# Bias attention: weighing in odd cycles only, a ring of 16 probability tiles, and the next block's maxima from cycle 4

**Profiler page.** One profiled execution on the slowest core, in us unless ns is written; L12 is line 12 of the kernel. 1 busy time (PEld: TensorE's weight loads), 2 busy tenths in 40 slices (PEclk: granted clock), 3 DMA queues, 4 the chain that ended last, 5 costly groups with the idle time before them and its releaser, 6 DMA issues. The chain is left out here.

```text
span 8523.7 us, 125863 instructions
## 1 busy us (share of the span) xinstructions
PE 7632.1 (90%) x41908; PEld 5495.3 (64%) x41908; DVE 6548.0 (77%) x7404; ACT 4581.3 (54%) x12756; POOL 6071.8 (71%) x3149
## 2 busy tenths in 40 slices
PE   6999999999996759999999999967999998888798
PEld 3444444444442348888888888835868778788775
DVE  5677676677674769999999999876878638999734
ACT  3445544545542457777777777513656614454404
POOL 1767766767772569999999999803868808999705
PEclk7999999999998769999999999978999989888888
DMA  6222222222212564444444444352000000000000
GB/s 173 45 57 49 52 52 57 52 50 49 49 37 113 211 209 109 103 107 108 108 107 107 104 109 109 99 231 81 25 22 23 33 37 21 1 1 1 22 9 21
DMA packets 517245, 628.66 MB, mean 74 GB/s; under 512 B 284104, under 2 KB 320464, under 8 KB 508816
## 3 DMA queue, kind: packets, MB, share of 16 engines
q1 hardware_dynamic: 516624, 620.94, 26.9%
HBM read 413.32 MB, written 173.81 MB: 69 GB/s over the span
## 5 line engine op out<-in xcount | busy, mean ns | idle before, releaser
L1684 POOL TENSOR_TENSOR m_c_h<-m_h,m_c 128x2048 f32<-128x2048 f32 x520 | 2341.4, 4578 | 44.9 <-DVE m_h L1671 44.8
L1671 DVE TENSOR_TENSOR_SCAN m_h<-m_decay,m_ps_x 128x1024 f32<-128x1024 f32 x1040 | 2272.1, 2263 | 89.8 <-issue 59.2
L1584 PE MATMUL m_ps_y<-m_c_h,m_ident 128*128 128x256 f32 x8320 | 1981.2, 381 | 2.2 <-POOL m_c_h L1684 2.2
L1002 DVE TENSOR_REDUCE l_max_by_cell<-l_ps_all 128x32 f32<-128x512 f32 x2048 | 1321.5, 685 | 725.5 <-PE l_ps_all L792 718.8
L930 ACT ACTIVATE l_probs<-l_ps_all 128x512 f32<-128x512 f32 x2048 | 1077.2, 602 | 1224.1 <-PE l_ps_all L828 1223.3
L1584 PEld LDWEIGHTS m_ps_y<-m_c_h,m_ident 128*128 128x128 f32 x8320 | 1511.6, 190 | 175.1 <-POOL m_c_h L1684 4.5
L987 POOL TENSOR_TENSOR l_probs_added<-l_probs 128x512 f32<-128x512 f32 x704 | 902.9, 1282 | 670.1 <-ACT l_probs L930 666.2
L2698 POOL TENSOR_TENSOR s_late<-s_late,s_products 128x1024 f32<-128x1024 f32 x352 | 857.8, 2478 | 307.7 <-ACT s_products L2680 307.7
L2238 POOL TENSOR_TENSOR l_probs_low<-l_probs,l_probs_high 128x512 fp32r<-128x512 f32 x512 | 663.2, 1305 | 540.4 <-ACT l_probs_high L2221 530.3
L1608 ACT ACTIVATE m_b_diagonals<-m_steps,m_b_rows 128x32 fp32r<-128x32 f32 x4160 | 966.8, 306 | 3.2 <-DMA m_b_rows<-b_t 3.1
L2649 PE MATMUL s_ps_all<-s_m_parts,s_bins_high 128*128 128x256 f32 x4096 | 803.3, 298 | 155.8 <-DVE s_acc L2739 150.3
(11 more groups left out here) (390 smaller groups left out, 11672.6 us busy)
## 6 DMA issues: line engine op xcount, KB each, us to landing
m_delta_u<-du_t SPq DMA_DIRECT2D x1040, 128.0 KB, 3.6
m_c<-c_windows SPq DMA_DIRECT2D x130, 512.0 KB, 4.2
l_queries<-q_parts SPq DMA_DIRECT2D x192, 256.0 KB, 4.7
du_t<-m_delta_u_high SPq DMA_DIRECT2D x128, 256.0 KB, 3.0
du_t<-m_delta_u_low SPq DMA_DIRECT2D x128, 256.0 KB, 3.0
ys<-m_y SPq DMA_DIRECT2D x256, 126.0 KB, 4.8
m_direction<-ys SPq DMA_DIRECT2D x12, 2048.0 KB, 14.3
l_q_parts<-q_parts SPq DMA_DIRECT2D x32, 512.0 KB, 8.4
```

The source lines that it names most:

```text
L1002: dve.tensor_reduce(dst, src, AX.X, ALU.max).then_inc(max_taken, 1)
L1584: ins = pe.matmul(y_ps[:, group % 2, 0:DIRS * SPAN].rearrange("p (d t) -> p d t", d=DIRS), ident[:, :], ch[:, group % CH, :, n, :], start= ...
L1671: dve.tensor_tensor_scan(h[:, u % H, :], decay[:, pair % 2, ct, k % 2, :, :].rearrange("p n t -> p (n t)"), x_ps[:, u % X, :], 0.0, ALU.mu ...
L1684: pool.tensor_tensor(ch[:, group % CH, 2 * pair % DIRS:2 * pair % DIRS + 2, :, :].rearrange("p d n t -> p d (n t)"), h[:, 2 * pair % H:2 * ...
```

**Timings so far.**

- time, median of 3: 8542.6 us (8539.28 to 8546.05)
- the profiled execution: 8525.73 us, span 8523.7 us
- TensorE matmuls busy in the span: 7632.1 us (90%)
- VectorE / ScalarE / GpSimd busy in the span: 6548.0 / 4581.3 / 6071.8 us
- from 600 to 900 us, in the attention: matmuls: 281.18 us of 300, granted clock 0.99
- the same stretch: VectorE / ScalarE / GpSimd: 211.54 / 150.88 / 210.91 us

**Reference program.**

```python
# q, k, v: (B, heads, 4096, 32), after group norm and one projection
pos = relative_position_bias(q by row and column, pos_emb_h, pos_emb_w)   # (B, heads, 4096, 4096)
scores = einsum('bnqd,bnkd->bnqk', q, k) / sqrt(32) + pos
attn = softmax(scores, axis=-1)
out = einsum('bnqk,bnkd->bnqd', attn, v)
```

**Change tried.** Groups of three tiles were weighed in every cycle, one or two at a time; after the change they are weighed only in cycles 1, 3, 5 and 7: three groups in cycles 1, 3 and 5, two in cycle 7 (the three of cycle 1 belong to the block before). The ring of probability tiles grows from 14 to 16. The next block's reduction of maxima begins in cycle 4, not 5 (with 16 units of the block after next, not 12, in the cycles from there on), and with it the turn, the shift of the row bias and the fold come one cycle earlier; the jobs move from cycles 1 and 3 to 0 and 2. The turn of the bias moves from cycle 4 to 3, and in its cycle from ahead of the scores to behind them.

```diff
     EACH = 3
     GATHERED = -(-KT // EACH)
     ADDS = KT - GATHERED
-    SLOTS, SUM_SLOTS, HELD = 14, 4, 3
-    EARLY, EARLY_FROM = 12, 5
+    SLOTS, SUM_SLOTS = 16, 4
+    EARLY, EARLY_FROM = 16, 4
     MAX0, OUT, TURNED = 4, 6, 7
-    JOBS, JOB_AT = 2 * NTB, (1, 3)
-    TURN_BIAS_AT, TURN_AT, SHIFT_AT, FOLD_AT = 4, 5, 6, 7
+    JOBS, JOB_AT = 2 * NTB, (0, 2)
+    TURN_BIAS_AT, TURN_AT, SHIFT_AT, FOLD_AT = 3, 4, 5, 6
...
     def weighed_in(c):
 
-        return [n for n in range(GATHERED) if -(-(tiles_of(n)[-1] + 3) // GROUPS) == c]
+        return [n for n in range(GATHERED) if -(-(tiles_of(n)[-1] + 3) // GROUPS) // 2 * 2 + 1 == c]
...
                     units = units_in(row, c)
-                    if c == TURN_BIAS_AT and row + 1 < ROWS:
-                        for it, n in jobs_in(row, JOB_AT[-1]):
-                            job_taken(it, n)
-                        turn_bias(row + 1)
                     for block_of, u in units[0:2]:
                         max_unit(block_of, u)
                     if after < ROWS:
...
                     for block_of, u in units[3:4]:
                         max_unit(block_of, u)
+                    if c == TURN_BIAS_AT and row + 1 < ROWS:
+                        for it, n in jobs_in(row, JOB_AT[-1]):
+                            job_taken(it, n)
+                        turn_bias(row + 1)
                     if c == TURN_AT and row + 1 < ROWS:
                         turn(row + 1)
                     if after < ROWS:
```

**Estimate beforehand.** The prediction took TensorE to set the pace of the bias attention. Per block, -1.7 + 1.4 + 1.5 - 0.4 = +0.8 us, times 64, about +50 us, led to 8590 us, range 8525 to 8650.

**Effect.** The edit cost 1.0% of the run time.

The kernel after takes 8632.19 us (median of 4, 8611.68 to 8641.49); the kernel before took 8544.33 us beside it. The ratio is 1.0101, 95% interval 1.0076 to 1.0126: about 88 us slower, on the side that was forecast, 42 us above the predicted 8590 us and inside its range. The profiled execution has a span of 8609.6 us against 8523.7 us before, 86 us more.

What follows compares the result with a forecast made beforehand.

Steps and rivals of the forecast that it cites:

- That the kernel would be slower: Whole kernel: predicted 8590 us, range 8525 to 8650; chance of slower 0.70, within 0.2% 0.12, faster 0.18.
- The sum of gains and costs: Per block of the bias attention: -1.7 + 1.4 + 1.5 - 0.4 = +0.8 us, times 64, about +50 us.
- The row-bias DMA wait ends: End of cycle 7, before L828: doing maxima, shift and copies one cycle earlier ends a wait of 1.3 us per block.
- The four switches between weighing and scoring: TensorE, per block: four changes between weighing and scoring go, at about 0.1 us each by estimate.
- Cycle 4 without weighing waits for the maxima reduction: Cycle 4: cover falls from 1.7 to about 0.4 us, so TensorE's wait for VectorE grows by about 1.4 us.
- Cycles 0 and 2 are held by the fourth exponential: Cycles 0 and 2: ScalarE already sets them, so removing weighing hardly shortens them while odd cycles grow; about 1.5 us.
- A few tenths of score waits may go: TensorE's scores: a few tenths of waits that remain hidden before the change may go, -0.4 us per block.
- The other side: ScalarE and VectorE get ahead in odd cycles, even ones run at TensorE's pace: about 8450 us; chance of faster 0.18.
- A block of 38.55 us: Bias attention before the change: a query block of eight cycles, from 746 exponential tiles, 32 per block, in 900 us.

**Why the kernel became slower, and where the prediction was right and wrong.**

The change has two halves that pull against each other. The earlier schedule of maxima, turns, shift and jobs makes the kernel faster: alone it took 8436.72 us, ratio 0.9889. Moving all weighing into the odd cycles makes it slower: alone, with the ring of 16, it took 8596.45 us, ratio 1.0084. Together they gave 1.0101. The main cause is that the even cycles lost the weighing that had filled TensorE's time while VectorE and ScalarE finished. The halves also clash: on the old schedule the odd-only weighing adds 1.04 us per block (39.34 against 38.30), on the earlier one 2.96 us (39.62 against 36.66). The old schedule waits for the maxima in cycle 5, an odd one, where three weighed groups then covered the wait; the earlier one waits for them in cycle 4, an even one, where nothing was left to cover it. Against the kernel with the earlier schedule alone, cycles 4 and 5 of a block take 1.78 us more (12.01 against 10.23, of which 0.97 us are matmuls at the lower clock) and cycles 0 to 3 take 1.19 us more (19.32 against 18.13); the last two are equal. With two of the three groups of cycle 5 put back into cycle 4 the kernel took 8480.97 us, ratio 0.9942, which takes the whole loss away and more.

- **That the kernel would be slower.** Right. The sum of gains and costs, +0.8 us per block, had the right sign; measured were +1.32.
- **The row-bias DMA wait ends (-1.3 us per block).** Right: 1.25 us per block before (mean of 62 blocks), none after. The slow matmuls that followed some of these waits went too; that gain, 0.41 us per block in cycle 0, was not in the prediction.
- **The four switches between weighing and scoring give 0.4 us.** Not found. No run isolates it, but cycles 6 and 7 can be compared: the kernel after weighs two groups in cycle 7 and none in 6, the kernel with the earlier schedule alone one in each, and the two cycles take 8.29 us together in both.
- **Cycle 4 without weighing waits for the maxima reduction (+1.4 us).** Right in mechanism and about in size. An undisturbed cycle 4 takes 5.58 us, though it holds no weighing; with one group in it, it takes 5.61 us, so a group of 0.86 us was free there, and with two it takes 5.62 us. With two groups in cycle 4 instead of in cycle 5 the two cycles take 9.44 us, against 11.04 undisturbed in the kernel after: the lost cover costs 1.60 us. The recorded idle time before the third maximum matmul of the cycle only grew from 0.83 to 1.41 us per block; the rest of the idle time is spread between three scores that now wait for exponentials (1.47 us for three, where 0.86 was usual).
- **Cycles 0 and 2 are held by the fourth exponential, which stands behind the job's copy (+1.5 us).** Right in mechanism: with the copy moved behind the fourth exponential they fell from 4.01 and 4.00 to 3.35 and 3.34 us, 1.32 us per block. In size too: leaving out the slow matmuls of the kernel before, cycles 0 to 3 grew from 17.74 to 19.32 us, 1.58 us, of which 1.19 us come from the odd-only weighing and the rest from the earlier schedule. In the kernel before, though, TensorE did not wait for that exponential; a margin of 0.15 us was left.
- **A few tenths of score waits may go (-0.4 us).** Not found, and in the recorded waits it went the other way: scores waited 0.07 us per block for exponentials before and 0.90 us after, the latter all in cycles 0 and 2.
- **The step that failed: the sum priced waits only as idle time.** TensorE's clock falls after the long stall of cycle 4, and this term was missing. In the kernel after, 40 of 62 blocks have matmuls at about half speed behind the wait, at 0.97 us per block; the kernel before had them in 16 of 62, at 0.41. The difference, 0.56 us per block or 36 us over 64 blocks, is nearly the whole of the 42 us by which the forecast was too low. Without the slow matmuls on either side a block grew from 37.89 to 38.65 us, 0.76 us against the 0.8 of the sum. That it came so close is in part luck: the two gains of 0.4 us each were not found, and in their place the earlier schedule brought something that the sum did not name. With two groups ahead of the maxima reduction in both, the wait for it was 0.83 us per block before and 0.45 us with the earlier schedule (two groups put back into cycle 4), and the wait of 0.2 us in front of the turned bias went too. The run that filled the 1.4 us wait with five extra matmuls per block shows the cause: VectorE took as long as before (4.94 us in both kernels from the last maximum matmul of cycle 3 to the third of cycle 4), the granted clock in the attention went from 0.97 to 1.00, cycles 4 and 5 lost 0.98 us, and the kernel took 8569.03 us (ratio 1.0045 against 1.0101).
- **The other side, that ScalarE and VectorE would get ahead in the long odd cycles.** It did not come. Scores for the next cycle need the banks that the exponentials empty, and each batch of exponentials starts when L828 closes its scores, so ScalarE sat idle in odd cycles and could not use them: in the kernel after it idled 453.5 us of 900, over all cycles, nearly all of it for L828, against 451.5 us before. This side was priced at about 8450 us, though its gain of 1.7 us per block times 64 is 109 us and gives about 8434 us.
- **A block of 38.55 us.** 746 exponentials in 900 us give 38.6 us, and the cycle starts in the trace 38.30 us; no term of the sum hangs on it.

The Trainium skill, in "TensorE: Matmul & The Clock Gate", section "HAM oscillation — how this bites in real kernels", describes a kernel in which a wait that recurs in each tile makes TensorE throttle again each time. The traces of the kernel after agree in kind, but not for each block: the stall is on VectorE in place of a DMA, it was followed by slow matmuls in 40 of 62 blocks, and 0.97 us per block was lost.

Open is what exactly decides whether a stall is followed by slow matmuls. The kernel with the earlier schedule alone idles 1.29 us per block before the same maximum matmul, with the clock at full speed in all 62 blocks; the kernel after idles 1.41 us, with ScalarE's waits just ahead of it, and loses the clock in 40. The size of the stall alone does not decide it: in the kernel after it lies between 1.41 and 1.45 us in each of 61 blocks, and 21 of them keep the full clock. In the kernel with the job's copy behind the fourth exponential, from block 7 to 60 two blocks lose the clock and two keep it in turn, with the same stall in all. In the kernel before all 16 stretches of slow matmuls stand behind a DMA wait of 1.38 us or more, but 10 more waits of that size were not followed by any.

**What to carry to other kernels.**

Where an engine's order is fixed, work that depends on nothing late is cover: spread it so that it lies in front of the long waits, and before gathering it in fewer places ask, for each cycle that loses it, which engine then ends last. When several works are shifted at once, ask in which cycle the longest wait lies afterwards: here the maxima moved into a cycle that lost its cover by the same change. Small fixed costs saved by gathering (switches, here about 0.1 us each by estimate) are soon lost when a group of 0.86 us that was free in a wait has to be paid for elsewhere. Put side work of an engine behind what the next stage waits for: moving one copy behind the fourth exponential gave 1.32 us per block.

**What the hardware showed that was not expected.**

A stall of 1.4 us on TensorE, in an attention that keeps it 94% busy, can be followed by a stretch at half the clock: the granted clock was 0.66 over the 5 us from 1030 us on in the kernel after, and a weighing pass took 1.06 us instead of 0.59. The kernel before has the same behind a DMA wait, in TensorE's timeline:

```profile
1093.84 0.51 PE L828 MATMUL l_ps_all<-l_row_bias_parts,l_cells 32*128 32x512 f32 x4 [1.61 <-DMA l_row_bias_parts<-l_row_bias_low]
...
1094.75 0.91 PE L842 MATMUL l_ps_all<-l_probs_added,l_ones 128*32 128x512 f32 x1
...
1095.45 1.06 PE L842 MATMUL l_ps_all<-l_probs_added,l_ones 128*32 128x512 f32 x1
```

The fall does not come at once: the wait ended at 1093.84, and the first pass that runs slow starts at 1094.75, 0.9 us later. Five useless matmuls per block in the place of the wait kept the clock up in 61 of 62 blocks and made the kernel after 0.56% faster, with not one necessary operation removed.
